# Attention scores from q as it lies, on halves and quarters of TensorE's array, in place of a zero-padded block form of q

### Which function is being tuned?

```python
q, k, v = to_heads(x @ w_qkv)               # [b, 12, 196, 64] each
dots = einsum('bhid,bhjd->bhij', q, k) * scale[h]
se = dots.mean(axis=heads)                  # mean over the heads
dots[i, i] = -inf
keep = top_k(dots, 147)                     # of the 196 scores of each row
attn = softmax(where(keep, dots, -inf) + se)
out = (attn @ v) merged @ w_out + b_out
```

### Which lines change?

q is kept in two buffers in turn and is used where it lies; `qz` and its 12 DMAs per image are gone, the two to `ql` stay. A slot of tokens 0 to 127 holds two heads, of two pairs; its stationary matrix is 64 deep and 128 wide, and both heads of a pair are multiplied one after the other on the upper and the lower half of the array, into two PSUM banks. A slot of tokens 128 to 191 holds four heads in quarters, 64 deep and 64 wide. Two slots of the first kind are made in one go. The score matmuls stand earlier in TensorE's order, the first two slots of an image in the last step of the image before, and ScalarE copies a slot's scores one step earlier. The left-over tokens are the fourth slot, and VectorE treats them together with the third. The mean over the heads comes out of its product in the right order for tokens 0 to 127, so two tiles of it are duplicated and not four, in one unit and not two. VectorE's statistics of the next image and of the one before stand in other rounds. The diff, cut to its core (the constants of the layout, the copies of the transposed softmax, and the same renamings elsewhere are left out):

```diff
@@ -53,21 +53,33 @@
 
 
 
-DUOS = [None]
-for _pp in range(PAIRS // 2):
-    DUOS += [((2 * _pp, 0), (2 * _pp, 1)), ((2 * _pp + 1, 0), (2 * _pp + 1, 1)), ((2 * _pp, 2), (2 * _pp + 1, 2))]
-SLOTN = len(DUOS)
-TURNS = SLOTN - 1
+C01, C2, LEFT = "tokens 0 to 127", "tokens 128 to 191", "left-over tokens"
+KINDS = [C01, C01, C2, LEFT, C01, C01, C2, C01, C01, C2]
+GROUP = [0, 0, 0, 0, 1, 1, 1, 2, 2, 2]
+FIRST = [0, 0, 2, 2, 4, 4, 6, 7, 7, 9]
+SLOTN = len(KINDS)
+LSLOT = KINDS.index(LEFT)
+TURN = [(0,), (1,), (2, 3), (4,), (5,), (6,), (7,), (8,), (9,)]
+TURNS = len(TURN)
 RING = 4
-COPIED = [(0, 1), ()] + [(g,) for g in range(2, SLOTN)]
-UNITS = 14
-U_TX, U_QK, U_SE, U_SPREAD, U_V = 0, 1, 7, 8, 10
+UNITS = 13
+U_TX, U_QK, U_SE, U_SPREAD, U_V = 0, 1, 7, 8, 9
 XDMAS = 4 * CH
-QDMAS = 2 * (PAIRS + 1)
...
         xnT = sb("xnT", [KC, 2, TOK])
-        qT = sb("qT", [128, PAIRS, TOK])
-        dstage = qT[:, 0:RC + 1, :]
+        qT = [sb(f"qT{i}", [128, PAIRS, TOK]) for i in range(2)]
+        dstage = qT[0][:, 0:3, :]
         kT = [sb(f"kT{i}", [128, PAIRS, TOK]) for i in range(2)]
-        qz = [sb(f"qz{i}", [128, PAIRS, RC, 2, DH]) for i in range(2)]
         ql = [sb(f"ql{i}", [128, PAIRS * (RESTALL + 2 * REST)]) for i in range(2)]
...
-        S = [ps(f"S{i}", [128, 512]) for i in range(2)]
+        S = ps("S", [128, 2, 512])
         PTB = ps("PTB", [128, 512])
         AVB = ps("AVB", [128, 512])
...
                 for s in range(2):
                     rows = slice(s * DH, (s + 1) * DH)
-                    for p in range(PAIRS):
-                        sp.dma_start(qz[par][rows, p, :, s, :],
-                                     qT[rows, p, 0:RC * DH].rearrange("k (c r) -> k c r", c=RC)).then_inc(q_spread, 16)
                     sp.dma_start(ql[par][rows, :].rearrange("p (a r) -> p a r", a=PAIRS)[:, :, s * REST:(s + 1) * REST],
-                                 qT[rows, :, RC * DH:TOK]).then_inc(q_spread, 16)
+                                 qT[par][rows, :, RC * DH:TOK]).then_inc(q_spread, 16)
 
             sp.wait_ge(init_pool, 1)
...
                 bank = unit_bank(n, par, U_SE)
                 pe.wait_ge(proj_out, n * UNITS + U_QK + PAIRS)
-                for j, (lo, hi) in enumerate(((0, 128), (128, TOK))):
-                    for p in range(PAIRS):
-                        last = mm(bank[0:hi - lo, j * TOK:(j + 1) * TOK], qT[:, p, lo:hi], kT[par][:, p, :],
-                                  start=(p == 0), stop=(p == PAIRS - 1))
+                for p in range(PAIRS):
+                    mm(bank[:, 0:TOK], qT[par][:, p, 0:128], kT[par][:, p, :], start=(p == 0), stop=False)
+                mm(bank[:, 0:TOK], id_mean[:], diag_b[:, 0, :], start=False, stop=True)
+                for p in range(PAIRS):
+                    last = mm(bank[0:TOK - 128, TOK:2 * TOK], qT[par][:, p, 128:TOK], kT[par][:, p, :],
+                              start=(p == 0), stop=(p == PAIRS - 1))
                 last.then_inc(proj_mm, 1)
 
-            def spread_mean(n, par, u):
-
-                bank = unit_bank(n, par, U_SPREAD + u)
+            def spread_mean(n, par):
+
+                bank = unit_bank(n, par, U_SPREAD)
                 pe.wait_ge(proj_out, n * UNITS + U_SE + 1)
-                for j in range(2):
-                    c = 2 * u + j
-                    g, d = (c // 2, c % 2) if c < RC else (1, 2)
-                    k, cols = (128 if g == 0 else TOK - 128), (128 if c < RC else RESTALL)
+                for j, cols in enumerate((128, RESTALL)):
                     o_ap = bank[0:cols, j * TOK:(j + 1) * TOK]
-                    mm(o_ap, dup[0:k, d, 0:cols], se_nat[0:k, g, :], start=True, stop=False)
-                    last = mm(o_ap, id_se[:, 0:cols], diag_b[:, c, :], start=False, stop=True)
+                    mm(o_ap, dup[:, j, 0:cols], se_nat[:], start=True, stop=False)
+                    last = mm(o_ap, id_se[:, 0:cols], diag_b[:, 1 + j, :], start=False, stop=True)
                 last.then_inc(proj_mm, 1)
 
-            def scores(b, par, g):
-
-                if g == 0:
-                    pe.wait_ge(q_spread, (b + 1) * 16 * QDMAS)
-                if not (zero(b) and g < 2):
-                    pe.wait_ge(x_copied, b * SLOTN + g - 1)
-                if g == 0:
-                    o_ap = s_view[0][0:RESTALL, 0, :]
-                    for p in range(PAIRS):
-                        mm(o_ap, ql[par][:, p * RESTALL:(p + 1) * RESTALL], kT[par][:, p, :], start=(p == 0), stop=False)
-                    last = mm(o_ap, id_b[:, 0:RESTALL], diag_b[:, RC, :], start=False, stop=True)
-                else:
-                    for j, (p, c) in enumerate(DUOS[g]):
-                        o_ap = s_view[g % 2][:, j, :]
-                        mm(o_ap, qz[par][:, p, c], kT[par][:, p, :], start=True, stop=False)
-                        last = mm(o_ap, id_b[:], diag_b[:, c, :], start=False, stop=True)
+            def scores01(b, par, g):
+
+                if not (b == 0 and g == 0):
+                    pe.wait_ge(x_copied, b * SLOTN + g)
+                pe.wait_ge(proj_out, b * UNITS + U_QK + PAIRS)
+                for t in range(2):
+                    p, cols = 2 * GROUP[g] + t, slice(t * TOK, (t + 1) * TOK)
+                    for s in range(2):
+                        rows = slice(s * DH, (s + 1) * DH)
+                        mm(S[:, s, cols], qT[par][rows, p, 0:128], kT[par][rows, p, :], start=True, stop=False)
+                    for s in range(2):
+                        last = mm(S[:, s, cols], id_b[:], diag_b[:, 0, :], start=False, stop=True)
+                        if t == 1:
+                            last.then_inc(scored, 1)
+
+            def scores2(b, par, g):
+
+                pe.wait_ge(x_copied, b * SLOTN + g)
+                for t in range(2):
+                    p = 2 * GROUP[g] + t
+                    for s in range(2):
+                        rows = slice(s * DH, (s + 1) * DH)
+                        mm(S[t * DH:(t + 1) * DH, s, 0:TOK], qT[par][rows, p, 128:RC * DH], kT[par][rows, p, :],
+                           start=True, stop=False)
+                for s in range(2):
+                    last = mm(S[:, s, 0:TOK], id_b[:], diag_b[:, 1, :], start=False, stop=True)
                 last.then_inc(scored, 1)
+
+            def scores_left(b, par):
+
+                pe.wait_ge(q_spread, (b + 1) * 16 * QDMAS)
+                o_ap = S[0:RESTALL, 0, TOK:2 * TOK]
+                for p in range(PAIRS):
+                    mm(o_ap, ql[par][:, p * RESTALL:(p + 1) * RESTALL], kT[par][:, p, :], start=(p == 0), stop=False)
+                mm(o_ap, id_b[:, 0:RESTALL], diag_b[:, 2, :], start=False, stop=True).then_inc(scored, 1)
 
...
                 for g in range(SLOTN):
-                    for s_g in COPIED[g]:
-                        scores(b, par, s_g)
+                    if g == 1:
+                        scores2(b, par, 2)
+                        scores_left(b, par)
+                    if g == 3:
+                        scores01(b, par, 4)
+                    if g == 5:
+                        scores2(b, par, 6)
+                    if g == 6:
+                        scores01(b, par, 7)
+                    if g == 8:
+                        scores2(b, par, 9)
+                    if g == 9 and follows:
+                        scores01(n, npar, 0)
                     if g == 0:
...
                             down(m)
                         if follows:
-                            spread_mean(n, npar, 0)
-                            spread_mean(n, npar, 1)
+                            spread_mean(n, npar)
                     if g == 9 and past:
...
                 qk(0, 0, p)
             mean_scores(0, 0)
-            spread_mean(0, 0, 0)
-            spread_mean(0, 0, 1)
+            spread_mean(0, 0)
+            scores01(0, 0, 0)
 
...
                     last = nc.scalar.copy(v[:, ic, hf * (INNER // 2):(hf + 1) * (INNER // 2)], bank[0:TC, 0:INNER // 2])
                 elif u == U_SE:
-                    nc.scalar.mul(se_nat[:, 0, :], bank[:, 0:TOK], -1.0 / HEADS)
-                    last = nc.scalar.mul(se_nat[0:TOK - 128, 1, :], bank[0:TOK - 128, TOK:2 * TOK], -1.0 / HEADS)
-                elif u == U_SPREAD:
-                    last = nc.scalar.copy(se[par][:, 0:2, :].rearrange("p a b -> p (a b)"), bank[:, 0:2 * TOK])
+                    nc.scalar.mul(se[par][:, 0, :], bank[:, 0:TOK], -1.0 / HEADS)
+                    last = nc.scalar.mul(se_nat[:], bank[0:TOK - 128, TOK:2 * TOK], -1.0 / HEADS)
                 else:
-                    nc.scalar.copy(se[par][:, 2, :], bank[:, 0:TOK])
-                    last = nc.scalar.copy(se[par][0:RESTALL, RC, :], bank[0:RESTALL, TOK:2 * TOK])
+                    nc.scalar.copy(se[par][:, 1, :], bank[:, 0:TOK])
+                    last = nc.scalar.copy(se[par][0:RESTALL, 2, :], bank[0:RESTALL, TOK:2 * TOK])
                 last.then_inc(proj_out, 1)
...
```

(142 more changed lines are left out.)

5 lines of the change are left out of this document (2 added, 3 removed).

### What does the profiler show before the change?

How to read it: one execution, slowest core, us unless ns; L and a number is a source line. 1 busy time by engine, 2 the same in 40 slices (tenths; PEclk the granted TensorE clock), 3 DMA queues, 4 the chain that set the end, 5 groups by cost and what they waited for, 6 DMA issues and landing times.

```text
span 5047.1 us, 103003 instructions
## 1 busy us (share of the span) xinstructions
PE 4688.2 (93%) x28684; PEld 3950.2 (78%) x28684; DVE 4873.5 (97%) x25009; ACT 3028.8 (60%) x8460; POOL 2866.8 (57%) x4758
## 2 busy tenths in 40 slices
PE   5899999999999999999999999999999999999995
PEld 4787887887787888887888788878878878878873
DVE  2899999999999999999999999999999999999996
ACT  2466566566566566566566565665665665665653
POOL 2555655655655655655655555556555556556553
PEclk7999999999999999999999999999999999999996
DMA  3111111112112112112112112112211211211100
GB/s 81 24 29 24 27 28 25 27 24 29 27 22 31 27 22 31 27 23 30 27 23 30 27 23 29 28 23 29 29 23 27 30 22 27 31 23 27 29 16 3
DMA packets 322675, 136.39 MB, mean 27 GB/s; under 512 B 222383, under 2 KB 321621, under 8 KB 321877
## 3 DMA queue, kind: packets, MB, share of 16 engines
q1 hardware_dynamic: 322100, 129.80, 17.6%
HBM read 81.53 MB, written 9.63 MB: 18 GB/s over the span
## 4 chain that ended last, share of the span: by engine, by line
DVE 50%; PE 34%; issue 6%; POOL 5%; ACT 4%; SPq 0%; DMA 0%; POOLq 0%; DVEq 0%; ACTq 0%
DVE sc L1199 24%; DVE m L1194 21%; PE TOKB L345 11%; PE PROJ L378 3%; DVE z L1220 3%; PE AVB L456 3%; PE S L429 2%; PE PROJ L398 2%; PE PTB L441 2%; PE S L424 2%; PE PROJ L387 1%; PE PROJ L411 1%; ACT x_side L671 1%; PE TOKB L354 1%; DVE bn L1141 1%
## 5 line engine op out<-in xcount | busy, mean ns | idle before, releaser
L1199 DVE MATCH_REPLACE8 sc<-m,sc 128x196 f32<-128x196 f32 (+1 forms) x7296 | 2438.4, 337 | 0.0
L1194 DVE MAX8 m<-sc 128x8 f32<-128x196 f32 (+1 forms) x7296 | 2206.7, 341 | 48.3 <-ACT xs L728 48.3
L998 POOL TENSOR_TENSOR xs<-xs,se 128x392 f32<-128x392 f32 x576 | 586.5, 1018 | 1051.0 <-ACT xs L728 1051.0
L735 ACT ACTIVATE z<-z,mn 128x196 f32<-128x196 f32 (+1 forms) x1216 | 547.0, 455 | 443.9 <-DVE mn L1220 441.1
L345 PE MATMUL TOKB<-w_tok,x_side 128*98 128x193 f32 x3072 | 673.9, 373 | 0.0
L1005 POOL TENSOR_TENSOR rv<-rs,mone 128x2 f32<-128x2 f32 (+1 forms) x640 | 446.1, 697 | 396.3 <-ACT z L735 396.3
L345 PEld LDWEIGHTS TOKB<-w_tok,x_side 128*98 128x98 f32 x3072 | 649.5, 307 | 4.3
L378 PE MATMUL PROJ<-xnT,w_qkv 96*128 96x196 f32 x3072 | 604.4, 350 | 3.0 <-ACT xnT L698 0.8
L345 PE MATMUL TOKB<-w_tok,xw 128*98 128x193 f32 x3072 | 564.3, 337 | 29.4 <-DVE w_tok L1121 20.0
L1008 POOL TENSOR_SCALAR z<-z,rv 128x196 f32<-128x196 f32 (+1 forms) x1216 | 542.3, 457 | 63.6
L345 PEld LDWEIGHTS TOKB<-w_tok,xw 128*98 128x98 f32 x3072 | 538.2, 254 | 39.8 <-DVE w_tok L1121 20.3
(11 more groups left out here) (164 smaller groups left out, 7809.3 us busy)
## 6 DMA issues: line engine op xcount, KB each, us to landing
xw<-in_x SPq DMA_DIRECT2D x384, 182.0 KB
qz<-qT SPq DMA_DIRECT2D x768, 48.0 KB, 2.1
out_tokens<-o SPq DMA_DIRECT2D x64, 147.0 KB
xw<-in_x SPq DMA_DIRECT2D x384, 7.0 KB
w_tok<-in_wcorner SPq DMA_DIRECT2D x1, 2304.0 KB
ql<-qT SPq DMA_DIRECT2D x128, 6.0 KB, 1.9
w_qkv<-in_wqkv SPq DMA_DIRECT2D x1, 1728.0 KB
xq<-in_wcenter SPq DMA_DIRECT2D x1, 1152.0 KB
```

Of the source, the lines that this page charges most:

```text
L735: last = A(z[i][0:rows, j, :], z[i][0:rows, j, :], ACT.Exp, bias=mn[i][0:rows, j:j + 1], scale=-1.0, accum_out=rs[i][0:rows, j:j + 1])
L998: ins = P.tensor_tensor(t[:], t[:], m_, ALU.add)
L1194: V.max(top[0:rows, t, :], t_sc[0:rows, j, :]).then_inc(steps, 1)
L1199: V.match_replace(out=t_sc[0:rows, j, :], in_to_replace=top[0:rows, t, :], in_values=t_sc[0:rows, j, :], imm_value=-BIG).then_inc(steps, 1)
```

### How fast was the old version?

| | |
|---|---|
| Median of three runs | 5031.84 us |
| Profiled execution | 5048.98 us, span 5047.1 us, granted TensorE clock 0.968 |
| VectorE busy | 4873.5 us (97%) |
| TensorE busy | 4688.2 us (93%) |
| The same from 252 to 4900 us, of 4648 us | VectorE 4629.4 us, TensorE 4418.9 us |
| ScalarE busy | 3028.8 us (60%) |
| GpSimd busy | 2866.8 us (57%) |
| DMA | 322,675 packets, 136.39 MB |
| Chain that ended last | VectorE 50%, TensorE 34%, issue 6%, GpSimd 5%, ScalarE 4% |

### Faster or slower?

Slower: a run takes 11.5% more time than it did.

The changed kernel is slower: its four runs took 5608.38, 5613.65, 5805.32 and 5814.09 us (median 5709.48 us) against 5029.31 us for the kernel before. The two longer runs were disturbed; the ratio of the undisturbed runs is 1.1147, with a 95% interval of 1.1095 to 1.1199, and all that follows compares with 5611 us, the mean of the two undisturbed ones. The profiled execution took 5613.65 us, with a granted TensorE clock of 0.908 against 0.968.

The account below looks back on a forecast made before the run. The prediction took VectorE to bound the kernel. It summed 15 us of statistics' wait, 8 us from fewer DMAs at the start and 5 us from earlier copies to 28 us off 5031.8: 5004 us, range 4978 to 5028.

Parts of the forecast that it names:

- VectorE bounds the middle: From 252 to 4900 us VectorE is busy 4629.4 of 4648 us, so at most 18.6 us can be won there.
- Halves overlap: Score matmuls on TensorE: 24 half-depth ones per image for 18 full ones, expected to overlap and free about 4 us per image.
- Shorter work on TensorE: In the long middle, time freed on TensorE should remove most of VectorE's wait for layer-norm statistics: about 15 us.
- The start gains 8 us: At the start, SyncE issues twelve fewer spreading DMAs before loading image 1, bringing its token product forward by 7.8 us.
- about 5 us from earlier copies: While the pipeline fills, scores copied one slot earlier take about 5 of the 13.4 us that VectorE waits for them.
- The other side: Halves do not overlap, TensorE becomes the limit at 1.75 us more per image: about 5130 us; chance of slower 0.11.

### Why was the prediction wrong?

The forecast was 5004 us, a little faster; the kernel takes 5611 us, 11.5% more than before by the ratio 1.1147.

**The main cause is the new order of slots and turns in the loop that joins TensorE, ScalarE, GpSimd and VectorE from one image's statistics to the next.** (A turn is the set of tiles that VectorE selects together.) The change makes the left-over tokens the fourth slot, selected by VectorE in one turn of three tiles with the third slot, and puts the wait for the next image's statistics into that turn. So the third slot's exponentials come late. ScalarE waits 7.0 us for them, with the copy of the attention result, the copies of v and the transposed tokens standing behind them; TensorE waits 3.35 us for the tokens in every image, where it waited 1.3 us at most and in 22 images before, and comes back at half its clock, as it had done behind the shorter wait; and VectorE waits 3.8 us for the logits. With the old order of slots and turns and the old rounds of the statistics, and the half-array scores, the new mean, the two buffers of q and a first score product at the head of the last step kept, the kernel took 5192 us (ratio 1.0271): about 419 us came back, and the waits for the tokens and for the logits were gone. The score products moved with their slots in it, so their place in TensorE's order is part of what was put back. Which of the three parts of that order, the slot's place, the turn or the rounds, weighs how much was not separated.

**The second cause is the place of the next image's first scores.** They stand at the head of the last step, use both PSUM banks, and wait for ScalarE's copy of the last slot, 2.1 us per image, with TensorE at a lowered clock behind it. With them behind 24 instructions of the token product, that alone, the kernel took 5399 us (ratio 1.0682), 212 us less. With both put right it took 5117 us (ratio 1.0123). The two overlap: the second is worth 212 us in the new order and 75 us in the old one.

The lowered clock is part of both, and its share was not measured by itself. The product for the mean cost 377.5 us in the changed kernel against 271.6 us before, and 377.9 us in the one of 5117 us too, where VectorE was busy 97% of the span: there the slower product cost little or nothing.

Point by point:

- *VectorE bounds the middle, and at most 18.6 us can be won there.* Right for the kernel before. From it the prediction took that a change which leaves VectorE's work alone could lose nothing either. That step failed. The loop through TensorE already ended up to 0.8 us after VectorE in 28 of the images, so each handoff made later in it shows in full: in the kernel before, a wait on the score banks made one slot stricter, and nothing else, made it 4.5% slower.
- *Halves overlap, so TensorE gains about 4 us per image.* Right in kind: the score matmuls fell from 567.2 to 370.9 us, 3.1 us per image, and with the same matmuls at full depth they took 584.2 us. It was worth nothing in this order: that full-depth kernel took 5612.6 us, the same time. TensorE's total rose all the same, from 4688.2 to 4874.9 us, as its clock fell from 0.968 to 0.908: the q and k products took 723.0 us against 604.4 us, the one for the mean 377.5 us against 271.6 us. The Trainium skill, "TensorE: Matmul & The Clock Gate", in Part 3 on packing small matmuls, says that matmuls on different row groups of the array run at the same time. The trace agrees in part: 170 ns per half-depth instruction (261.8 us over 1536) against 268 ns at full depth (411.6 over 1536), which is a factor of 1.6 for two halves.
- *Shorter work on TensorE removes most of VectorE's 18.6 us of waiting for the statistics, 15 us.* Wrong in sign: the wait grew to 182.8 us from 252 to 5500 us, and one of 232.8 us for the logits came with it. The prediction added up busy times where the order of the waits decides. It saw that the scores were copied one slot earlier, and not that the selection of the third slot and the first scores now stood behind later events.
- *The start gains 8 us from 12 fewer DMAs and about 5 us from earlier copies.* The first was nearly right: image 1's statistics began 6.4 us earlier (145.04 against 151.45 us). VectorE's wait for its first copies in the whole run fell from 48.3 to 26.3 us. Beside 580 us it did not show.
- *The other side: slower only if halves do not overlap, to about 5130 us.* The condition did not hold, and the kernel became slower by another road. The rival named the right engine and left out its order, its waits and its clock.

What stays open is the last 1.2%. With both causes gone, VectorE was busy 97% of the span as before, and its last passes of a slot (the instruction that joins the selected scores and the mean of a tile) took 511.3 us where they had taken 429.5 us, which has the size of the rest; no run took that excess away by itself there. The 75 us that the place of the first scores costs in the old order come, as far as the waits show, from that wait of TensorE, 2.2 us per image; how much of them is the wait and how much the clock behind it was not separated. The runs speak against VectorE's stalls beside GpSimd as their source: with a GpSimd sum cut into eighths VectorE's last passes lost 116 us, TensorE's wait stayed at 134.0 us in all, and the kernel still took 5210 us.

### What carries over to other kernels?

When an engine is busy 99% of the middle, look for the second loop that ends within a microsecond of it, and follow each moved wait around that loop before adding up busy times. A turn in which an engine waits for the next image should not also hold back the results that other engines need to produce what it waits for, and work that must wait for a buffer should stand behind work that can run. Gaps of TensorE cost more than their length when the granted clock falls behind them.

### What did the runs show of the hardware?

A two-input instruction of VectorE can stand still while GpSimd adds. In the changed kernel, one last pass of a slot and the sum beside it, from the timelines of VectorE and of GpSimd:

```profile
2161.90 3.67 DVE L1259 CUSTOM_DVE_ANT_0 z<-sc,xs 128x196 f32<-128x196 f32 x1
```

```profile
2161.65 3.70 POOL L984 TENSOR_TENSOR xq<-xq 96x1568 f32<-96x1568 f32 x1 [1.08 <-ACT xq L716]
```

The pass takes 0.35 us where no such sum runs (at 2146.20 us, for one); here it ends 0.2 us after the sum. It counts as busy time, so it hides in a busy share: VectorE's 5044.8 us hold about 160 us of it (589.5 against 429.5 us in that group). The Trainium skill, "GPSIMD Engine Reference", section "Key points", says that GpSimd shares its SBUF interfaces with VectorE and contends with its instructions that have two inputs in SBUF; the trace agrees.

The period of the loop was steady to 0.02 us through most of the changed kernel: statistics at 1250.68, 1336.01, 1421.35 and 1506.68 us, 85.33 us each. The kernel with each score matmul over all 128 rows has 213 us more of score work and the same period (2016.85, 2102.18, 2187.51 us). With the first scores behind the token product the period was 81.92 us, as steady. Not every kernel that TensorE's loop bounds settles so: with ScalarE's copy of the attention result put first, the steps were 83.5, 84.1 and 85.0 us in turn. Why the period settles, and at these values, is not shown. What it means for the reader is that an equal time does not prove a piece of work free: within such a period 213 us of it left no trace, and in another order it may cost.
